# A linear kernel of four layers: the latent matrix as two up tiles, the expert weight product formed in the first expert block, norms over four tiles, and a prologue by token half

## The edit

- expert and fc2 are no longer loaded and multiplied in the prologue. They are loaded during the end of layer 2, split into high and low parts, and multiplied (12 matmuls) behind the first expert block's up groups.
- fc1 becomes two more up tiles of the expert layer (`LATENT`). Four groups of 12 matmuls form x_latent (`xl`) there; the last down pass multiplies `xl` by the 256x512 product in two k steps instead of x by the 512x512 matrix in four.
- At the ends of layers 1, 2 and 3 statistics and normalization go over four tiles instead of two, and the turns come later: at up tiles and token tiles 2 and 3 of the next block instead of 0 and 2, with banks 4 and 5 for the last pair of a gated block.
- The prologue's groups go over pieces 0 and 1 for the first token half, then for the second; the turns of tiles 4 to 7 stand behind the second and fourth group.

```diff
--- before.py
+++ after.py
@@ -121,7 +121,7 @@
                 b.units.append(u)
         if b.final:
             norms += NT
-            scales += NT // 2
+            scales += NT // 2 if b.moe else NT // 4
     ssd = Block("SSD", 0, 0, True)
     ssd.norm0 = NT
     for i, b in enumerate(blocks):
@@ -134,7 +134,10 @@
     return blocks, units
 
 
-TILES = {"M": 14, "F": 11, "E": 8}
+TILES = {"M": 14, "F": 11, "E": 10}
+LATENT = (4, 5)
+P1 = [(piece, half, f) for half in range(2) for piece in range(2) for f in range(2)]
+P1 += [(piece, half, f) for piece in range(2, 5) for half in range(2) for f in range(2)]
 PIECES = 5
...
-    lat_hi, e = place("lat_hi", [KD, D], F32R, at=e_t)
-    lat_lo, e = place("lat_lo", [KD, D], F32R, at=e)
+    xl_hi, e = place("xl_hi", [2, T], F32R, at=e_t)
+    xl_lo, e = place("xl_lo", [2, T], F32R, at=e)
+    e2_hi, e = place("e2_hi", [2, D], F32R, at=e)
+    e2_lo, e = place("e2_lo", [2, D], F32R, at=e)
+    assert e == up_odd_at
+    ex, _ = place("ex", [2, 2 * P + D], at=ux_at)
+    ex_lo, e = place("ex_lo", [2, 2 * P + D], F32R, at=ux_at)
+    ex_hi, e = place("ex_hi", [2, 2 * P + D], F32R, at=e)
...
             load_gain(0, ln1)
             load_x(1)
             load_win(0)
-            sp.dma_start(lat_exp[:, :, :], t["expert"]).then_inc(S["lat_in"], 16)
-            sp.dma_start(lat_fc2[:, :, :], t["fc2"]).then_inc(S["lat_in"], 16)
             load_x(2)
...
-            sp.dma_start(lat_fc1[:, :, :], t["fc1"]).then_inc(S["fc1_in"], 16)
...
@@ -445,11 +448,16 @@
                 load_up(layer, tile)
             ahead = 2
             for b in blocks:
+                if b.attention:
+                    sp.wait_ge(S["m7_mm"], len(units))
+                    sp.dma_start(ex[:, :, 0:2 * P], t["expert"]).then_inc(S["lat_in"], 16)
+                    sp.dma_start(ex[:, :, 2 * P:], t["fc2"]).then_inc(S["lat_in"], 16)
                 for p in range(len(b.pairs)):
                     load_down(b, p)
-                    for layer, tile in ups[ahead:ahead + b.pairs[p]]:
+                    more = b.pairs[p] + (2 if b.layer == "E" and p == 1 and not b.final else 0)
+                    for layer, tile in ups[ahead:ahead + more]:
                         load_up(layer, tile)
-                    ahead += b.pairs[p]
+                    ahead += more
...
@@ -645,13 +653,22 @@
                         lo_sums(*freed)
                     if not first and not u.last:
                         prepare(*own)
+                if b.layer == "E" and not b.final:
+                    pool.wait_ge(S["ex_hi"], 1)
+                    for k in range(2):
+                        ins = pool.tensor_tensor(ex_lo[:, k, :], ex[:, k, :], ex_hi[:, k, :].bitcast(F32), ALU.subtract)
+                    ins.then_inc(S["ex_lo"], 1)
+                    split_lo(b, 0)
+                    for tile in (4, 5):
+                        lo_up("E", tile)
+                    for i in (1, 2, 3):
+                        split_lo(b, i)
+                    for tile in (6, 7, 8, 9):
+                        lo_up("E", tile)
+                    continue
                 if b.layer == "E":
                     for i in range(4):
                         split_lo(b, i)
-                        if not b.final:
-                            lo_up("E", 4 + i)
-                    if not b.final:
-                        continue
...
-            for n in range(2):
-                act.wait_ge(S["e2_mm"], n + 1)
-                copy(lat_e2[:, n, :], bank[4 + n][:, :], "e2_done")
             for j in range(4):
                 evac_hi(j, j, 6 + j % 2)
             hi_win(1)
-            evac_p1(0)
-            evac_p1(1)
-            for j in range(4, 6):
-                evac_hi(j, j, 6 + j % 2)
-            for n in range(KD):
-                evac_lat(n)
-                if n < 2:
-                    evac_hi(6 + n, 6 + n, 6 + n)
-            evac_p1(2)
-            evac_p1(3)
+            for g in range(4):
+                evac_p1(g)
+                if g % 2:
+                    for j in (g + 3, g + 4):
+                        evac_hi(j, j, 6 + j % 2)
...
+            def normalize_half(b, q):
+
+                scales(b, q)
+                for tile in range(4 * q, 4 * q + 4):
+                    normalize(b, tile // 4, tile % 4)
...
                 elif pending is not None:
-                    scales(pending, NT // 2 - 1)
+                    normalize_half(pending, 1)
                     for u in range(2):
-                        normalize(pending, NT // 2 - 1, u)
+                        evac_hi(b.norm0 - 4 + u, 4 + u, 6 + u)
                 activate(b, g + 1, 1)
                 if pending is not None:
                     for u in range(2):
-                        evac_hi(pending.norm0 + NT - 2 + u, NT - 2 + u, 6 + u)
+                        evac_hi(b.norm0 - 2 + u, NT - 2 + u, (6 if ssd else 4) + u)
                 hi_down(b, p)
...
@@ -962,29 +979,39 @@
                 for i in range(8):
                     activate(b, b.group0 + i, i % 2)
                     if i == 0 and pending is not None:
-                        scales(pending, NT // 2 - 1)
+                        normalize_half(pending, 1)
+                        act.wait_ge(S["lat_in"], 32)
+                        copy(ex_hi[:, :, :], ex[:, :, :], "ex_hi")
+                    if i in (2, 3) and pending is not None:
                         for u in range(2):
-                            normalize(pending, NT // 2 - 1, u)
-                    if i == 2 and pending is not None:
-                        for u in range(2):
-                            evac_hi(pending.norm0 + NT - 2 + u, NT - 2 + u, 6 + u)
+                            evac_hi(b.norm0 - 8 + 2 * i + u, 2 * i + u, 6 + u)
                     if i == 3:
                         hi_down(b, 0)
-                    if i in (4, 5):
-                        split_hi(b, i - 4)
+                    if i == 4:
+                        split_hi(b, 0)
+                        hi_down(b, 1)
+                    if i == 5:
                         if pending is not None:
-                            hi_up("E", i)
-                    if i == 5:
-                        hi_down(b, 1)
-                        if pending is not None:
-                            for half in range(2):
-                                act.wait_ge(S["gateT_mm"], half + 1)
-                                copy(xn[half][0:8, :], bank[4 + half][0:8, :], "gateT_done")
-                            copy(lat_hi[:, :, :], lat[:, :, :], "mixhl_hi")
+                            for tile in LATENT:
+                                hi_up("E", tile)
+                        split_hi(b, 1)
+                if pending is not None:
+                    for half in range(2):
+                        act.wait_ge(S["gateT_mm"], half + 1)
+                        copy(xn[half][0:8, :], bank[4 + half][0:8, :], "gateT_done")
+                    for n in range(2):
+                        act.wait_ge(S["e2_mm"], n + 1)
+                        copy(e2_hi[:, n, :], bank[6 + n][:, :], "e2_hi")
                 for i in (2, 3):
                     split_hi(b, i)
-                    if pending is not None:
-                        hi_up("E", 4 + i)
+                if pending is not None:
+                    for tile in (6, 7):
+                        hi_up("E", tile)
+                    for i in range(4):
+                        act.wait_ge(S["xl_mm"], i + 1)
+                        copy(xl_hi[:, i % 2, (i // 2) * HALF:(i // 2 + 1) * HALF], bank[i][:, :], "xl_hi")
+                    for tile in (8, 9):
+                        hi_up("E", tile)
...
                 if b.seven:
                     own = heir(b.layer, b.units[-1].tile)
@@ -1059,11 +1083,12 @@
                     hi_up(*own)
                     hi_sums(*own)
                     if b.final:
-                        for q in range(NT // 2 - 1):
-                            down_pair(b, q + 1, (b, q))
-                            if b.layer == "F" and q == 0:
-                                for tile in (2, 3):
-                                    hi_up("E", tile)
+                        normalize_half(b, 0)
+                        for tile in range(4):
+                            evac_hi(b.norm0 + tile, tile, 6 + tile % 2)
+                        if b.layer == "F":
+                            for tile in (2, 3):
+                                hi_up("E", tile)
                     continue
                 if b.opening:
                     for i in range(2, 4):
@@ -1078,9 +1103,12 @@
                         for u in range(2):
                             normalize(b, q, u)
                 if b.attention:
-                    down_pair(b, 0, (pending, NT // 2 - 1))
-                    for p in range(1, NT // 2):
-                        down_pair(b, p, (b, p - 1))
+                    normalize_half(pending, 1)
```

(221 more changed lines are left out.)

16 lines of the change are left out of this document (4 added, 12 removed).

## The program it belongs to

```python
# layer 1, first part: rmsnorm, then the input projection (1280 features and 4 heads' dt)
h = rmsnorm(x, ln1_w); zxbcdt = h @ w_in.T      # then conv, SSD scan, w_out, and a gated MLP ("M")
...
# layer 2: gated MLP ("F"); layer 3: linear value-only attention on one position ("A")
...
# layer 4 ("E")
logits = x @ gate_w; routing_weights, _ = top_k(logits, 2)
shared_out = (relu(x @ up_w) ** 2) @ down_w                  # 512 -> 1024 -> 512
x_latent = x @ fc1_w                                         # 512 -> 256
expert_out = x_latent @ expert_w                             # 256 -> 256
routed_out = (expert_out * sum(routing_weights)) @ fc2_w     # 256 -> 512
x = layernorm(x + layernorm(shared_out + routed_out, gamma, beta))
```

## Where the time went without the edit

| | before |
|---|---|
| time, median of 3 (lowest to highest) | 747.49 us (746.32 to 749.4) |
| the profiled execution's own time, and its span | 747.12 us, 745.4 us |
| PE busy | 708.9 us (95%), 3130 matmuls |
| VectorE, ScalarE, GpSimd busy | 433.0, 298.5, 339.1 us |
| chain that ended last | PE 85%, DVE 9%, issue 2%, ACT 2%, DMA 1% |
| longest wait of PE | 11.6 us, for the load of fc2 at the start |
| PE busy, 382 to 412 us (end of layer 1) | 28.22 of 30 us |
| PE busy, 560 to 582 us (end of layer 2) | 21.96 of 22 us |
| PE busy, 640 to 660 us (down pass of the first expert block) | 17.93 of 20 us, clock 0.91 |

### One profiled run, no edit

One profiled execution on the slowest core, in us unless ns is written; L12 is line 12 of the kernel. 1 busy time (PEld: TensorE's weight loads), 2 busy tenths in 40 slices (PEclk: granted clock), 3 DMA queues, 4 the chain that ended last, 5 costly groups with the idle time before them and its releaser, 6 DMA issues.

```text
span 745.4 us, 8703 instructions
## 1 busy us (share of the span) xinstructions
PE 708.9 (95%) x3130; PEld 558.8 (75%) x3130; DVE 433.0 (58%) x831; ACT 298.5 (40%) x503; POOL 339.1 (45%) x275
## 2 busy tenths in 40 slices
PE   3899999999999999999999999999999999899992
PEld 1576844777888888888887888888888887788881
DVE  4755541699769544343439579444345993543576
ACT  1423425674333353352552433362452544504212
POOL 2111042886388848476652078758454101512411
PEclk9999999999999999999999999999999999999997
DMA  8599200100021111120210010120120001100002
GB/s 284 193 285 229 69 1 12 74 1 1 14 72 29 56 45 56 44 84 29 84 58 29 28 57 29 56 74 30 53 57 29 0 1 58 57 1 29 0 29 84
DMA packets 15690, 45.16 MB, mean 61 GB/s; under 512 B 2081, under 2 KB 2081, under 8 KB 14625
## 3 DMA queue, kind: packets, MB, share of 16 engines
q1 hardware_dynamic: 14784, 38.32, 14.7%
q0 software_dynamic: 864, 6.29, 4.1%
HBM read 42.51 MB, written 2.10 MB: 60 GB/s over the span
## 4 chain that ended last, share of the span: by engine, by line
PE 85%; DVE 9%; issue 2%; ACT 2%; DMA 1%; SPq 0%; ACTq 0%; DVEq 0%
PE bank L1617 25%; PE bank L1619 24%; PE bank L1618 24%; PE bank L1721 4%; PE bank L1638 1%; DMA lat_fc<-in_fc 1%; DVE wd_lo L1368 1%; PE bank L1661 1%; DVE rest L1388 1%; PE bank L1669 1%; PE bank L1746 1%; PE bank L1772 1%; PE bank L1770 1%; DVE xs_lo L1418 1%; PE bank L1626 1%
## 5 line engine op out<-in xcount | busy, mean ns | idle before, releaser
L487 POOL TENSOR_TENSOR up_lo<-raw,up_hi 128x1024 fp32r<-128x1024 f32 (+1 forms) x35 | 78.4, 2243 | 168.5 <-ACT up_hi L696 168.5
L1617 PE MATMUL bank<-xT_hi,up_hi 128*128 128x512 f32 x374 | 147.9, 396 | 3.2 <-DVE xT_lo L1164 3.1
L1618 PE MATMUL bank<-xT_lo,up_hi 128*128 128x512 f32 x374 | 146.4, 391 | 0.0
L1619 PE MATMUL bank<-xT_hi,up_lo 128*128 128x512 f32 x374 | 146.4, 391 | 0.0
L607 POOL TENSOR_TENSOR h_lo<-hT,h_hi 128x1024 fp32r<-128x1024 f32 (+3 forms) x46 | 87.1, 1918 | 111.4 <-ACT h_hi L696 111.4
L1617 PE MATMUL bank<-wd_hi,h_hi 128*128 128x512 f32 x264 | 104.4, 396 | 3.1 <-DVE wd_lo L1368 2.1
L1618 PE MATMUL bank<-wd_lo,h_hi 128*128 128x512 f32 x264 | 103.5, 392 | 0.0
L1619 PE MATMUL bank<-wd_hi,h_lo 128*128 128x512 f32 x264 | 103.4, 392 | 0.0
L1617 PEld LDWEIGHTS bank<-xT_hi,up_hi 128*128 128x128 f32 x374 | 70.5, 189 | 20.2 <-DVE xT_lo L1164 2.6
L1619 PEld LDWEIGHTS bank<-xT_hi,up_lo 128*128 128x128 f32 x374 | 70.6, 189 | 14.8
L1618 PEld LDWEIGHTS bank<-xT_lo,up_hi 128*128 128x128 f32 x374 | 70.7, 189 | 14.6 <-issue 0.2
(11 more groups left out here) (220 smaller groups left out, 1371.8 us busy)
## 6 DMA issues: line engine op xcount, KB each, us to landing
raw<-in_up_M SPq DMA_DIRECT2D x14, 512.0 KB, 3.3
wps<-in_wp POOLq DMA_DIRECT2D x6, 1024.0 KB, 11.1
raw<-in_up_F SPq DMA_DIRECT2D x11, 512.0 KB, 3.1
raw<-in_down_M SPq DMA_DIRECT2D x6, 512.0 KB, 3.3
raw<-in_w_in SPq DMA_DIRECT2D x5, 512.0 KB, 7.2
raw<-in_down_F SPq DMA_DIRECT2D x5, 512.0 KB, 3.5
xres<-in_x SPq DMA_DIRECT2D x4, 512.0 KB, 7.5
wps<-in_wp SPq DMA_DIRECT2D x1, 2048.0 KB, 11.2
```

The lines of the kernel that those rows point to most:

```text
L487: pool.tensor_tensor(dst, src, hi.bitcast(F32), ALU.subtract).then_inc(S[f"w_lo{slot}"], 1)
L1617: pe.matmul(out, s_hi, m_hi, start=first, stop=False, skip_group_check=onto)
L1618: pe.matmul(out, s_hi, m_lo, start=False, stop=False, skip_group_check=onto)
L1619: return pe.matmul(out, s_lo, m_hi, start=False, stop=last, skip_group_check=onto)
```

## Expected

The prediction took TensorE, busy for 95% of the span, as the bound. Its terms, -8.3 + 13.6 - 3.8 - 7.7 - 1 = -7.2 us, led to a forecast of 740 us, range 732 to 748.

## Timing with the edit

The kernel needs nearly the same time, 0.47% less.

The changed kernel takes 742.91 us, median of 20 runs (741.31 to 749.59), against 747.33 us for the kernel before in the same comparison (744.38 to 749.4): a ratio of 0.9953, with a 95% interval of 0.9936 to 0.997. That is 2.2 to 4.8 us faster, 3.5 us by the ratio and 4.4 us between the two medians, where 7.5 us were forecast. The profiled execution took 743.91 us, with a span of 742.0 us.

The account below looks back on a forecast made before the run.

Parts of the forecast that it names:

- The prologue, put at -8.3 us: Prologue: turns some 3 us earlier, 6.9 us of fc1 product gone, a wait of about 1.6 us added; net -8.3 us.
- The turns were to start 3 us sooner: Prologue: without expert x fc2, turns can start some 3 us earlier, as first normalized tiles are ready from about 15 us.
- 5.3 us were forecast: Prologue: 16 passes of the fc1 product go, 6.9 us, less a wait of about 1.6 us for xT.
- The last down pass, put at -7.7 us: Last down pass: 48 matmuls (10.9 us) go, but VectorE's norms hold a pair at 9.3 us; -7.7 us.
- the first pair, put at 2.7 us: Last down pass: the first pair of tiles gives 2.7 us, beside three periods of 1.7 us each.
- The first expert block, put at +9.8 us: First expert block: added matmuls cost 13.6 us, and the vanished wait and half pace return 3.8 us.
- The terms of 10.9 and 2.7 us: First expert block: 48 latent matmuls add 10.9 us and 12 of the weight product 2.7 us.
- 3.8 us for the wait with the half pace behind it: First expert block: the 2.15 us down-weight wait and eight half-pace matmuls vanish behind the added work; -3.8 us.
- The layer ends, put at -1 us: Layer ends: the waits are under 2 us in all; counted as -1 us.
- The way to the other side: Three layer ends: later norms cost 2 to 3 us waits plus half clock, also in last pass; 753 us; slower 0.12.

## Looking back

### Why the prediction was wrong

The forecast was a gain of 7.5 us (747.5 to 740); the measured one is 2.2 to 4.8 us, 3.5 us by the ratio. The direction and the range of 732 to 748 us held, the size did not. The sum was put at -7.2 us, and over the profiled executions it came to -3.4 (745.4 to 742.0): the prologue gave 3.8 us less than forecast, the last down pass 1.6 less, and the layer ends 1.7 more.

**The main cause of the outcome.** TensorE work was taken out where other engines held the stage as well (the evacuation of the transposes and the split of w_in in the prologue, VectorE's norms in the last down pass), and put in where TensorE alone was the limit. 13.6 us of latent and weight-product matmuls enter the first expert block, and there they cost their full time: with 9.5 us of them left out the kernel took 733.88 us and the block was 9.56 us shorter. Against that stand 6.6 + 6.9 us of fp32 passes gone from the prologue, which brought only 4.5 us in the trace, and 10.9 us of matmuls gone from the last pass, which brought 6.1. That is 10.6 us gained against 13.6 us paid. What makes the kernel faster on balance are waits that went with the change: 3.7 us at the first expert down pass and 2.7 us at the ends of layers 1 and 2. In sum -4.5 - 2.7 - 0.1 + 13.6 - 3.7 - 6.1 = -3.5, beside -3.4 measured.

**The prologue, put at -8.3 us, came to -4.5: this is the step that failed.** The prediction took TensorE's stream, with one wait of 1.6 us for xT, as the prologue's length: turns 3 us sooner, 6.9 us of passes gone. Three terms, from the two profiles:

- The turns were to start 3 us sooner. They did start at 15.55 us instead of 17.99, but the expert product before had brought TensorE to full pace first: in the kernel before its first eight transposes took 1.04 us, now 1.94, and the next four 1.09 us instead of 0.63. The first product came 1.5 us sooner.
- From there to the dt product, a small one inside the input projection, 5.3 us were forecast (6.9 less the 1.6 us wait for xT, which was 1.67) and 4.7 came. The first products ran at half pace for longer, from 22.02 to 25.98 us against 24.36 to 27.73, which made 0.23 us up to the next turns; another 0.25 us is TensorE's restart behind the wait for xT.
- Then 1.75 us were given back, which the prediction did not have at all. TensorE reached the last piece of w_in, the weights of the input projection, before it was split: a wait of 1.39 us and its restart. ScalarE had the high part at 72.1 us, but VectorE, which idled until 73.26 us, did a convolution of 4.7 us first. With the split put ahead of that convolution the wait was gone and mix, the matmuls on `wps` and `wv` behind the projection, came 67.29 us after the first product instead of 69.05. The wait does not come in every profile, and not with the new prologue alone: of three other profiles with this prologue as it is, one had no wait, one 1.05 and one 1.58 us, while with the old prologue the kernel before had none and, with only its norms changed, 2.06 us. When the load lands differs from one execution to the next, and why stays open.

These are single profiles. Over all profiles that have one of the two prologues as it is, mix started at 95.55 and 96.76 us with the old prologue and at 91.07, 89.32, 91.28 and 89.83 us with the new one: 4.3 to 7.4 us sooner, 5.8 by the means, and in no pair the 8.3 us of the forecast. Part of the 4.5 us is thus chance of the two profiles; that the term was too large is not. Sixteen fp32 passes, 6.9 us, put back behind the turns brought the kernel to 747.35 us, 4.4 us more than the changed kernel (3.9 us by the ratios of 1.0005 and 0.9953). That is less than the passes take, and so the prologue was not TensorE's alone; but most of the difference is the wait for xT, which the prediction had, and the intervals do not exclude its 5.3 us.

**The last down pass, put at -7.7 us, came to -6.1.** The mechanism was right: VectorE's norms hold a pair of tiles near 9.3 us. Measured were 9.04, 9.17 and 9.57 us from pair to pair, where it had been 10.9 to 11.0. With four k steps of the routed product for each tile the pass took 58.0 us, with two, as in the changed kernel, 52.0, and with one step 52.0 again, so the 10.9 us of matmuls were worth 6 and further cuts nothing. What was mis-sized is the first pair, put at 2.7 us. VectorE's first add of it waits for GpSimd, not for TensorE, and came 8.8 us after the first routed matmul in both kernels (696.10 after 687.29, 698.75 after 689.97). Only the second add had waited for TensorE, 0.97 us: it came 11.2 us after the first routed matmul before (698.49) and comes 10.1 us after it now (700.09), 1.1 us sooner.

**The first expert block, put at +9.8 us, came to +9.95.** The terms of 10.9 and 2.7 us for 60 matmuls at 0.227 us, and 3.8 us for the wait with the half pace behind it (3.7 by difference), were right. The reason given for the second was not: the added work does not cover the wait. With most of it left out, the down pass still began without one. In the traces it is the order of the splits: ScalarE and VectorE now take the down weights before the next up tiles, the second load of them was issued at 618.69 us instead of 628.54, and VectorE's split was done at 626.35 us; before, it began at 640.80 us. That the size came out right while the reason was wrong is luck.

**The layer ends, put at -1 us, came to -2.7.** The kernel before with nothing changed but the norms over four tiles and the turns behind them had a ratio of 0.9967 (0.9946 to 0.9989), and the stretch from layer 1's MLP to layer 3 was 396.90 us instead of 399.64. TensorE's waits of 0.80 and 0.99 us at the end of layer 1 are gone, and 2.2 of the 2.7 us lie in the down pass that held them. The first norm there no longer meets GpSimd's weight split, beside which one small VectorE instruction took 1.99 us instead of 0.17; what this stall alone was worth was not separated from the norms. The way to the other side that the prediction named, waits of 2 to 3 us at each layer end and a lost clock, did not come about: from 382 to 412 us TensorE was busy for 30.00 of 30 us (28.22 before), as the turns had been moved back too.

### What to carry to other kernels

Work taken out of one engine's stream is worth no more than the distance to the next thing that the stage waits for; ask of each removal which load or split TensorE then reaches too early, and where a second engine's period lies (here 9.2 us a pair beside an estimated 8.2 us of TensorE, 36 matmuls at 0.227 us). Work that is only moved costs its full time where it arrives, if that stage is TensorE's from end to end. And where a change also reorders a helper engine, cost that order by itself: splitting the next stage's weights before those needed later went with 3.7 us here, more than the whole net gain, and with a convolution ahead of such a split in the prologue TensorE waited 1.4 us. And take the same stage from several profiles before its change is put down to an edit: mix started 1.2 us apart in two profiles with the old prologue, and up to 2.0 us apart in four with the new.

### What the runs showed of the hardware

- TensorE's half pace at its first products is not the same from one execution to the next, and not for the same kernel's prologue either. The 512-column matmuls stood 0.43 us apart from 22.02 to 25.98 us in the changed kernel (4.0 us) and from 21.71 to 28.10 us (6.4 us) in the kernel with sixteen fp32 passes put back, which differs from it only behind 37 us. The granted clock in the profile's rows is 0.51 for this stretch in the kernel before (24.36 to 27.73 us), the lower level of 1.2 GHz; for the changed kernel's stretch the rows have 1.00, though the starts stand as far apart, so here the pace is what can be relied on. The Trainium skill ("TensorE: Matmul & The Clock Gate", Part 1, the HAM clock gate) says that the same kernel measures 6, 11 or 14 slow matmuls from run to run; the traces here agree, with 9 and 14 by the spacing of the starts. In these two profiles it makes 1.04 us before the edit has acted.
- Work ahead of the first turns sets their pace: after 6.6 us of fp32 passes eight transposes took 1.04 us, and without them 1.94.
- A VectorE instruction on two columns took 1.99 us instead of 0.17 when it was issued 0.45 us into a 2.41 us GpSimd operation, and ended with it. The Trainium skill ("SBUF — State Buffer", Who interferes with whom) says that VectorE and GpSimd share a port pair, that `tensor_scalar` is among the operations that can take it, and that whichever issued first keeps it for its whole instruction. The rows of the kernel before agree, and so does a second case there at the end of layer 2, where the same instruction took 0.89 us (570.80 to 571.69) beside a GpSimd split that ended at 571.66; that the port is the reason was not tested by a run of its own.
- The load of the last w_in piece (512 KB) reached ScalarE 20.3 us after its issue in the changed kernel (50.74 to 71.05), with a DMA share of 1.03 to 1.13 from 40 to 72 us, 23.6 us after it in the kernel before (51.53 to 75.11), and 26.4 us after it (50.36 to 76.75) in the kernel before with only the norms changed.
